# Attention on Trainium2: output in two fixed banks, projections in two banks, key and query norms as column matmuls

## The diff under test

Each output half has its own bank of two, and the chains alternate between the other two banks. The key norms of a head are made in one batch after its last key chain, the query norms after its last query chain: 16 matmuls of one column each take a 128x128 tile of the squares as weights against a column of ones, and leave the squared norms of 2048 positions as 128x16. VectorE takes the maximum of each row, multiplies the identity with it, and after both batches one matmul with a matrix of ones brings the row maxima to all partitions. Squares of queries are taken right after their eviction. The weight units are spread over the slots that aren't the last of a block. The factor on the bound goes from 1.005 to 1.01. Head 0 keeps its norms.

```diff
--- before.py
+++ after.py
...
@@ -37,14 +37,14 @@
 ST_SLOTS = 5 * NU
 TOT_AT = 5 * NU + 3
 QZ_FROM = TOT_AT + 3
-QZ_SLOTS = 14 * NU - QZ_FROM
 QZ_TAIL = NT
 QZ_MAIN = NWU - QZ_TAIL
 Q1_AT = (6, 8, 10, 12)
 Q1_PUT = ((0, 3), (1, 1), (1, 3), (2, 1))
 VST = 130
 O_TR_AT = {14: 0, 15: 1, 16: 2, 17: 3}
-NORM_AT = (7, 8, 9, 10, 13, 14, 16, 17)
+K_END = ((1, 2, 4, 5), (1, 3, 5, 7))
+NORM_AT = ((6, 12, 14), (8, 16, 17))
 
 
 def unit_parts(qb, p):
...
@@ -75,13 +75,29 @@
     return [4 * a + b] if b < 2 else [4 * a + 2, 4 * a + 3]
 
 
+def late(hd):
+
+    return 1 if hd >= 12 else 0
+
+
+STAT_AT = [j for j in range(ST_SLOTS) if j % NU not in LAST]
+QUANT_AT = [j for j in range(QZ_FROM, 14 * NU) if j % NU not in LAST]
+
+
+def spread(slots, count, j):
+
+    if j not in slots:
+        return range(0)
+    k = slots.index(j)
+    return range(count * k // len(slots), count * (k + 1) // len(slots))
+
+
 def stat_range(j):
-    return range(NWU * j // ST_SLOTS, NWU * (j + 1) // ST_SLOTS) if j < ST_SLOTS else range(0)
+    return spread(STAT_AT, NWU, j)
 
 
 def quant_range(j):
-    k = j - QZ_FROM
-    return range(QZ_MAIN * k // QZ_SLOTS, QZ_MAIN * (k + 1) // QZ_SLOTS) if 0 <= k < QZ_SLOTS else range(0)
+    return spread(QUANT_AT, QZ_MAIN, j)
 
 
 def build_core():
...
@@ -209,11 +227,11 @@
     S2 = [PSA[:, 0:1024], PSA[:, 1024:2048]]
     BANK = ([PSA[:, i * 512:(i + 1) * 512] for i in range(4)]
             + [PSB[:, i * 512:(i + 1) * 512] for i in range(4)])
-    PROJ = BANK[7]
+    PROJ = [BANK[6], BANK[7]]
 
     def o_bank(k):
 
-        return BANK[4 + k % 3]
+        return BANK[4 + k % 2]
 
     def o_view(k):
         return o_bank(k)[:, 0:258].rearrange("p (s f) -> p s f", f=129)
...
@@ -554,15 +575,40 @@
             e.tensor_tensor(out=sq[idx % 4][:], in0=src[:, r * 512:(r + 1) * 512],
                             in1=src[:, r * 512:(r + 1) * 512], op=ALU.mult).then_inc(sq_done, 1)
 
-        def norm_reduce(idx, h, n, bank):
+        def norm_reduce(idx, n, bank):
             e.wait_ge(norm_mm, idx + 1)
-            e.tensor_reduce(out=nrm[:, 8 * h + n:8 * h + n + 1], in_=bank, axis=AX,
-                            op=ALU.max).then_inc(norm_max, 1)
+            e.tensor_reduce(out=nrm[:, n:n + 1], in_=bank, axis=AX, op=ALU.max).then_inc(norm_max, 1)
+
+        def square_of(h, kq, r):
+
+            if r == 0:
+                e.wait_ge(col_mm, 2 * (h - 1) + kq)
+            src = (qh if kq else kh)[h % 2]
+            e.tensor_tensor(out=sq[r][:], in0=src[:, r * 512:(r + 1) * 512],
+                            in1=src[:, r * 512:(r + 1) * 512], op=ALU.mult).then_inc(sq_done, 1)
+
+        def col_reduce(h, kq):
+
+            e.wait_ge(col_mm, 2 * (h - 1) + kq + 1)
+            e.tensor_reduce(out=kqm[:, kq:kq + 1], in_=PROJ[1][:, 0:16], axis=AX, op=ALU.max)
+            e.drain()
+            if h >= 2:
+                e.wait_ge(bc_mm, h - 1)
+            e.tensor_scalar(out=dg[:, kq * 128:(kq + 1) * 128], in0=ident[:], scalar1=kqm[:, kq:kq + 1],
+                            scalar2=None, op0=ALU.mult).then_inc(col_max, 1)
+
+        def cap_of_next(h):
+            e.wait_ge(bc_mm, h)
+            e.tensor_reduce(out=nmx[:, 2 * h:2 * h + 2],
+                            in_=PROJ[0][:, 0:256].rearrange("p (a b) -> p a b", b=128), axis=AX, op=ALU.max)
+            e.drain()
+            e.tensor_tensor(out=cap[:, h:h + 1], in0=nmx[:, 2 * h:2 * h + 1], in1=nmx[:, 2 * h + 1:2 * h + 2],
+                            op=ALU.mult).then_inc(cap_done, 1)
 
         def cap_of(h):
             e.drain()
             e.tensor_reduce(out=nmx[:, 2 * h:2 * h + 2],
-                            in_=nrm[:, 8 * h:8 * h + 8].rearrange("p (a b) -> p a b", b=4), axis=AX, op=ALU.max)
+                            in_=nrm[:].rearrange("p (a b) -> p a b", b=4), axis=AX, op=ALU.max)
             e.drain()
             e.tensor_tensor(out=cap[:, h:h + 1], in0=nmx[:, 2 * h:2 * h + 1], in1=nmx[:, 2 * h + 1:2 * h + 2],
                             op=ALU.mult).then_inc(cap_done, 1)
...
@@ -637,7 +683,7 @@
             v_out(0, t, BANK[4 + t % 2])
             if t % 4 == 1:
                 for n in range(2):
-                    norm_reduce(2 * (t // 4) + n, 0, 4 * n + t // 4, BANK[6 + n])
+                    norm_reduce(2 * (t // 4) + n, 4 * n + t // 4, BANK[6 + n])
             if t % 4 == 3 and t + 1 < NT:
                 qk0_out(t // 4 + 1)
         cap_of(0)
...
@@ -648,34 +694,33 @@
             for i, (qb, p) in enumerate(UNITS):
                 g = hd * NU + i
                 hq = 4 * hd + qb
-                if hd + 1 < H and i - 1 in NORM_AT:
-                    n = NORM_AT.index(i - 1)
-                    norm_reduce(norm_index(hd + 1, n), hd + 1, n, o_bank(2 * hq + 2))
-                    if n == 7:
-                        cap_of(hd + 1)
                 if i in FIRST and hq >= 1:
                     o_out(hq - 1, 1)
                 if i in LAST:
                     o_out(hq, 0)
+                if hd + 1 < H:
+                    for kq in range(2):
+                        if i - 1 == NORM_AT[late(hd)][kq]:
+                            col_reduce(hd + 1, kq)
+                    if i - 1 == NORM_AT[late(hd)][2]:
+                        cap_of_next(hd + 1)
+                    if i - 1 in K_END[late(hd)]:
+                        r = K_END[late(hd)].index(i - 1)
+                        e.wait_ge(k_evac, kq_index(hd + 1, r) + 1)
+                        square_of(hd + 1, 0, r)
                 for c in fill_halves(hd, i):
                     if c % 2 == 1 and 8 <= c < 16:
-                        q_out(hd + 1, (c - 8) // 2, PROJ)
+                        q_out(hd + 1, (c - 8) // 2, PROJ[c // 2 % 2])
+                        e.drain()
+                        square_of(hd + 1, 1, (c - 8) // 2)
                     elif c % 2 == 1 and c >= 16:
-                        v_out(hd // 4 + 1, 4 * (hd % 4) + (c - 16) // 2, PROJ)
-                if hd + 1 < H and i + 1 in NORM_AT:
-                    n = NORM_AT.index(i + 1)
-                    if n < 4:
-                        e.wait_ge(k_evac, kq_index(hd + 1, n) + 1)
-                        square(norm_index(hd + 1, n), kh[(hd + 1) % 2], n)
-                    else:
-                        e.drain()
-                        square(norm_index(hd + 1, n), qh[(hd + 1) % 2], n - 4)
+                        v_out(hd // 4 + 1, 4 * (hd % 4) + (c - 16) // 2, PROJ[c // 2 % 2])
                 for u in stat_range(g):
                     stat_unit(u)
                 if g == ST_SLOTS:
                     weight_sums()
                 if g == TOT_AT + 1:
-                    thresholds(o_bank(2 * hq + 2))
+                    thresholds(PROJ[1])
                 for u in quant_range(g):
                     quant_unit(u)
         o_out(4 * H - 1, 1)
...
@@ -837,7 +882,7 @@
             e.drain()
             e.activation(out=negC[:, h:h + 1], in_=negC[:, h:h + 1], func=ACT.Exp, bias=0.0, scale=0.5)
             e.drain()
-            e.activation(out=negC[:, h:h + 1], in_=negC[:, h:h + 1], func=ACT.Relu, bias=c60_t[:], scale=1.005)
+            e.activation(out=negC[:, h:h + 1], in_=negC[:, h:h + 1], func=ACT.Relu, bias=c60_t[:], scale=1.01)
             e.drain()
             e.activation(out=negC[:, h:h + 1], in_=negC[:, h:h + 1], func=ACT.Identity, bias=0.0, scale=-1.0)
             e.drain()
...
@@ -881,7 +926,7 @@
                     exp_unit(g + 1)
                 for c in fill_halves(hd, i):
                     if c % 2 == 1 and c < 8:
-                        k_out(hd + 1, c // 2, PROJ)
+                        k_out(hd + 1, c // 2, PROJ[c // 2 % 2])
                 if hd == H - 1 and i in O_TR_AT:
                     otr_out(*divmod(O_TR_AT[i], 2))
                 if i == 18 and hd < 15:
...
@@ -1049,16 +1094,10 @@
             e.wait_ge(exp_done, g + 1)
             if g == 0:
                 e.wait_ge(v_evac, NT)
-            if i == 0:
-                e.wait_ge(norm_max, norm_index(hd, 7) + 1)
-            if i in FIRST and qb == 3 and hd + 1 < H:
-                e.wait_ge(norm_max, norm_index(hd + 1, 3) + 1)
-            if g == QZ_FROM:
-                e.wait_ge(th_done, 1)
             for half in range(2):
                 k = 2 * hq + half
-                if i in FIRST and k >= 3:
-                    e.wait_ge(o_evac, k - 2)
+                if i in FIRST and k >= 2:
+                    e.wait_ge(o_evac, k - 1)
                 for kt, q0, n, off in unit_parts(qb, p):
                     for s in range(max(2 * half, q0 // 128), 2 * half + 2):
                         mm = e.matmul(o_view(k)[:, s % 2, :],
...
@@ -1067,47 +1106,77 @@
                                       start=(kt == 0 and s % 2 == 0), stop=(kt == 4 * qb + s and s % 2 == 1))
             mm.then_inc(pv_mm, 1)
 
-        def proj_free(hd, c):
-
-            if c == 0 and hd == 0:
+        def chain_evac(hd, m):
+
+            if m < 4:
```

(89 more changed lines are left out.)

## What the kernel has to compute

```python
def attn(X):                                  # 16 heads of 128, S = D = 2048
    scale = 1.0 / sqrt(sqrt(128))
    Q = (X @ Wq.T + bq).reshape(B, S, H, 128) * scale
    K = (X @ Wk.T + bk).reshape(B, S, H, 128) * scale
    V = (X @ Wv.T + bv).reshape(B, S, H, 128)
    scores = where(causal, einsum('bqhd,bkhd->bhqk', Q, K), -inf)
    return einsum('bhqk,bkhd->bqhd', softmax(scores), V).reshape(B, S, D) @ Wo.T + bo

def ffn(h):                                   # I = 4096
    # act_quant: rows to int8 by their largest magnitude
    # weight_quant: s = mean|w|; clip(round(w / s), -1, 1) * s
    h = square(relu(act_quant(h) @ weight_quant(w_up).T))
    return act_quant(h) @ weight_quant(w_down).T

x = x + layernorm(attn(layernorm(x)))
x = x + layernorm(ffn(layernorm(x)))
```

## Where the time went without the edit

| | |
|---|---|
| median of 3 runs | 2338.65 us (2334.95 to 2339.22) |
| profiled execution | 2334.52 us, span 2333.0 us |
| TensorE matmuls busy | 2180.1 us, 93% |
| VectorE busy | 1306.2 us, 56% |
| ScalarE busy | 732.3 us, 31% |
| DMA | 348.36 MB, mean 149 GB/s |
| attention output matmuls (L1064), first to last start | 145.7 to 1151.6 us |
| norm matmuls (L981) | 128, first to last start 61.5 to 1119.0 us |
| norm reductions (L559) | 128 of 682 ns |
| exponentials (L851) | 320 of 985 ns |

### Its profile

How to read it: one execution, slowest core, us unless ns; L and a number is a source line. 1 busy time by engine, 2 the same in 40 slices (tenths; PEclk the granted TensorE clock), 3 DMA queues, 4 the chain that set the end, 5 groups by cost and what they waited for, 6 DMA issues and landing times.

```text
span 2333.0 us, 35521 instructions; the slowest of 8 cores (2318.7 to 2333.0 us)
## 1 busy us (share of the span) xinstructions
PE 2180.1 (93%) x12674; PEld 1087.2 (47%) x12674; DVE 1306.2 (56%) x2080; ACT 732.3 (31%) x913; POOL 165.3 (7%) x284
## 2 busy tenths in 40 slices
PE   3999999799998999888899999999999999999998
PEld 2544444354444444444444444454445444544443
DVE  4637777556666666674267883564256425642503
ACT  4623333233333333344532331222122112211211
POOL 0000000000000000000101010000000000000000
PEclk9999999899999999999999999999999999999999
DMA  9477687946557464865545554223422332233221
GB/s 239 134 164 245 198 242 221 225 146 166 150 149 180 146 172 142 202 183 125 163 156 178 197 193 153 73 94 122 146 73 98 124 141 73 91 116 137 73 73 73
DMA packets 102330, 348.36 MB, mean 149 GB/s; under 512 B 11632, under 2 KB 28048, under 8 KB 95888
## 3 DMA queue, kind: packets, MB, share of 16 engines
q1 hardware_dynamic: 64512, 201.36, 26.9%
q0 software_dynamic: 37648, 144.74, 23.0%
HBM read 329.27 MB, written 50.33 MB: 163 GB/s over the span
## 4 chain that ended last, share of the span: by engine, by line
PE 78%; DMA 8%; DVE 5%; issue 4%; DVEq 3%; ACT 2%; ACTq 0%; SPq 0%; POOL 0%; POOLq 0%
PE psB L965 15%; PE psA L1231 14%; PE psA L1212 12%; PE psB L974 8%; PE psB L1212 7%; DMA wbuf<-wffl 6%; PE psA L1176 6%; PE psB L1231 5%; PE psB L1064 3%; PE psA L1039 3%; PE psB L1176 2%; PE psT L1149 2%; PE psB L981 1%; ACT kh L831 1%; DVEq L581 1%
## 5 line engine op out<-in xcount | busy, mean ns | idle before, releaser
L851 ACT ACTIVATE pt<-psA,negC 128x1024 bf16<-128x1024 f32 (+1 forms) x320 | 313.5, 985 | 511.3 <-PE psA L1039 316.7
L1231 PE MATMUL psA<-wst,q2fm 128*128 128x512 fp8e4 x1536 | 336.6, 379 | 0.0
L1212 PE MATMUL psA<-wst,q1fm 128*128 128x512 fp8e4 x1280 | 280.2, 379 | 0.0
L965 PE MATMUL psB<-y_fm,wk 128*128 128x512 bf16 x1024 | 241.0, 383 | 30.3 <-ACT kh L831 11.0
L965 PE MATMUL psB<-y_fm,wq 128*128 128x512 bf16 x1024 | 244.9, 388 | 13.6 <-ACT kh L831 6.6
L974 PE MATMUL psB<-wv,y_fm 128*128 128x512 bf16 x1024 | 238.8, 379 | 7.6 <-DVE qh L548 5.9
L1231 PEld LDWEIGHTS psA<-wst,q2fm 128*128 128x128 bf16 x1536 | 149.2, 98 | 175.1
L1212 PEld LDWEIGHTS psA<-wst,q1fm 128*128 128x128 bf16 x1280 | 125.1, 98 | 150.1
L1064 PEld LDWEIGHTS psB<-vg,pt 128*128 128x128 bf16 x2176 | 150.0, 99 | 85.5 <-issue 16.3
L1064 PE MATMUL psB<-vg,pt 128*128 128x129 bf16 x2176 | 177.7, 222 | 9.2 <-ACT pt L851 9.0
L572 DVE TENSOR_REDUCE wst_c<-wbuf 128x1 f32<-128x1024 f32 x128 | 153.6, 1213 | 54.1 <-DMA wbuf<-wffl 53.7
(11 more groups left out here) (119 smaller groups left out, 2167.2 us busy)
## 6 DMA issues: line engine op xcount, KB each, us to landing
wbuf<-wffl SPq DMA_DIRECT2D x256, 512.0 KB, 5.2
wst<-t_sp POOLq DMA_DIRECT2D x128, 512.0 KB, 4.5
xt<-x SPq DMA_DIRECT2D x16, 1024.0 KB, 12.9
t_sp<-tq SPq DMA_DIRECT2D x128, 128.0 KB, 3.0
xr<-x POOLq DMA_DIRECT2D x16, 1024.0 KB, 7.1
out<-hb SPq DMA_DIRECT2D x16, 1024.0 KB, 4.6
wk<-wkl POOLq DMA_DIRECT2D x16, 512.0 KB, 10.0
wq<-wql POOLq DMA_DIRECT2D x16, 512.0 KB, 9.3
```

What stands on the lines that cost most here:

```text
L851: e.activation(out=p_t[g % 3][:, 0:w], in_=S2[g % 2][:, 0:w], func=ACT.Exp, bias=negC[:, hd:hd + 1], scale=1.0).then_inc(exp_done, 1)
L965: mm = e.matmul(bank, w[:, c * 128:(c + 1) * 128], y1_fm[:, c * S + r * 512:c * S + (r + 1) * 512], start=(c == 0), stop=(c == DC - 1))
L1212: mm = e.matmul(ffn_bank(gu), q1fm[:, c * 512 + t * 128:c * 512 + (t + 1) * 128], wslice(si, c % 8), start=(c == 0), stop=(c == DC - 1))
L1231: mm = e.matmul(ffn_bank(gu), q2fm[c // 16][:, (c % 16) * 512 + t * 128:(c % 16) * 512 + (t + 1) * 128], wslice(si, c % 8), start=(c == 0) ...
```

## Expected

TensorE was taken to bound the attention stage. Waits and clock, 55 - 10 + 3 + 8 - 5 = 51 us, plus 10 us for drained pipelines gave 61 us less: 2278 us, range 2245 to 2308.

## Measured

The kernel now needs 3.6% less time.

The changed kernel takes 2254.25 us in the median, against 2337.39 us for the kernel before beside it. The ratio is 0.9642, with a 95% interval from 0.9623 to 0.9661, so the kernel is about 83 us faster. In some executions of any of these kernels the cores of one die show a lower clock and take some per cent longer; the ratios leave these executions out, while the medians in us are over all. The profiled spans are 2333.0 and 2254.5 us, 78.5 us apart.

The account below looks back on a forecast made before the run.

Parts of the forecast that it names:

- TensorE bounds the stage and its short waits can be won: Attention stage: TensorE is busy 93% of the whole span, its idle time mostly short waits for VectorE and ScalarE.
- The size of the waits: TensorE in attention: of 62.3 us of norm and eviction waits, some 55 us go and about 10 us return.
- a second bank gives each eviction the time of a chain: Key, query and value chains: a second projection bank gives evictions a whole chain of time; their waits were 16.5 and 10.3 us.
- Whose waits they were: Norm matmuls waited 35.5 us for the previous norm's reduction; chains waited 16.5 us for key and 10.3 us for value evictions.
- keep them few: VectorE's queue: squares and column reductions behind weight units bring about 10 us of new waits; slots without quantising limit them.
- The price of the column matmuls: Norms of heads 1 to 15: 480 one-column matmuls at 82 ns, about 39 us, plus broadcasts about 4; saves some 3 us.
- The clock: Granted clock in attention: the first stall, around 440 us, stays; dips like the second end, giving 8 us back.
- The dip that was to end: Clock of 0.83 from 1000 to 1020 us, TensorE 76% busy; ending such dips was put at 8 us.
- kept by the DMA-bound weight statistics: First five heads: the DMA-bound weight statistics keep part of the gain, perhaps 5 us.
- emptied pipelines: Around each norm: shorter waits that TensorE spends with its pipeline drained, another 10 us to be gained.
- The strongest way to the other side: Bare 98 ns weight loads per one-column matmul, late VectorE partners, output blocks waiting in two banks: about 2355 us; slower 0.04.

## Afterwards

### Why the prediction was right, and which of its steps missed

The measured outcome, 2254.25 us against 2337.39 us, has one main cause: the second projection bank, together with a VectorE queue that is kept free ahead of each output eviction that the two remaining output banks need at once. All kernels in this table have column norms, which the old banks keep in the spare output bank and the new ones in the projection banks; it gives the ratio to the time before.

| | weight units in all slots | none in a block's last slot |
|---|---|---|
| one projection bank, three output banks | 0.9952 | 0.9915 |
| two projection banks, two output banks | 0.9812 | 0.9642 |

The new banks give 1.4% in the left column and 2.7% in the right one. The free last slots give 0.4% with the old banks, which is not resolved, and 1.7% with the new ones; the difference of these two gains, 1.3% with an uncertainty of some 0.8% from the four intervals, is narrowly resolved. From corner to corner, banks and slots give 3.1% of the whole 3.6%. Put into the kernel before alone, the free slots gave nothing (1.0025, interval 0.9988 to 1.0063), and column norms alone gave 0.5%. The free slots are thus worth something only where two output banks need the evictions in time.

**TensorE bounds the stage and its short waits can be won: right.** It was idle for 98.1 us of 1007 us there, and for 51.6 us of 928 us after; the stages behind took 1181.4 and 1181.8 us.

**The size of the waits: right in the net, by luck in its parts.** The forecast was 55 us gone and 10 us back, so 45 us. The named waits fell from 95.2 to 52.1 us, which is 43 us. But 78.5 us went (43.8 us for the old norms, and of the chains' 41.1 us for evictions all but 6.4), and 32.3 us came new: 14.7 us for output evictions, and 17.6 us for the reductions of the column norms. Another 3 us came in the small waits. The two misses cancel. The forecast that a second bank gives each eviction the time of a chain held. For the keys the old waits had been short, 46 of at most 0.7 us, close to the 0.78 us of a ScalarE eviction that the next chain needed done in the same bank.

**Whose waits they were: wrong.** The prediction counted the 35.5 us before norm matmuls as a cost of the norms. With the norms taken out of the kernel before, it got only 1.2% faster (0.2 to 2.2%), and the waits of TensorE stayed at 94.6 us against 95.2 us: they moved to the projection bank. VectorE is late by the weight unit ahead of the result, and the lateness shows wherever TensorE next depends on it. With the weight units of the kernel before pressed into fewer slots, the waits for its norm reductions grew from 38.1 to 45.6 us. With weight units in all slots of the changed kernel an output eviction of 0.58 us ran only after a quantising unit of 2.03 us, and TensorE was idle for 1.70 us. The Trainium skill, "TensorE: Matmul & The Clock Gate", the specification table at its head, states that VectorE's queue is strictly first in, first out. The trace agrees with that: the eviction began at 633.04 us, behind the unit that had begun at 630.95 us.

**The free last slots "keep them few": right in kind, far too small in weight.** They were a side remark and are worth 40 us of the 83 with the new banks. The remaining waits for output evictions are 14.7 us; without the free slots they were 46.4 us.

**The price of the column matmuls: missed, by 22 us of busy time.** The prediction took 82 ns each from the output matmuls of 129 columns, so 39 us. They took 17.5 us for 480, 36 ns each. So the work of the norms fell from 46.7 to 21.6 us, by 25 us, where 3 us were expected. In the account of the rows this mis-sized term is what makes the time lower than forecast. No run shows its worth alone in the new banks; with the old banks column norms gave 11 us in all.

**The clock: missed.** The forecast was 8 us back. Its mean over the stage is 0.98 in both kernels. The stall near 430 us stays, as forecast, with the clock at 0.92 and 0.84 and the DMA engines at a share of 1.03 and 1.01; from 400 to 450 us VectorE waits 24.9 us in nine waits for the feed-forward weights. The dip that was to end, 0.83 from 1000 to 1020 us, isn't in that stretch any more, but one of 0.83 now stands from 905 to 925 us, with the DMA engines at 1.02.

**The sum.** The forecast was 2278 us with a range of 2245 to 2308 us, which holds the measured 2254.25 us; the gain was 83 us where 61 were forecast. The forecast had 45 us of waits, 3 of work, 8 of clock, 5 kept by the DMA-bound weight statistics, and 10 for emptied pipelines. In the stage it was 43 us of named waits, 25 us of norm matmuls, and 11 us that the rows don't name (7 us of busy and 3 us of idle time), together 79 us; whether these 11 us are the emptied pipelines no run shows. That the whole lies near the forecast is in part luck, as the terms' misses offset each other. The strongest way to the other side had two parts. Bare weight loads of 98 ns did not come: 16 of them took 0.56 us. Output blocks that wait in their two banks came in part: 14.7 us, and 46.4 us with weight units in all slots.

What stays open: the second projection bank, the loss of the third output bank and the move of the norms into the projection banks were not separated, since there are only eight banks and four hold scores. The old norms in the new banks were not tried, so what column norms are worth in the final layout isn't known; leaving out all norms there brought 0.6%, uncertain by nearly as much. The forecast of 5 us kept by the DMA-bound weight statistics was not tested alone.

### What to carry to other kernels

A wait put down to one producer is not the price of that producer. When an in-order engine serves many short evictions and long filler work, ask what is late and by how much; removing one waiting place moves the wait to the next. Win twice at once: give each frequent result a second buffer, and place the filler so that it is never ahead of the result whose buffer is needed soonest.

### What the runs showed that was not expected

A matmul of one column with its own 128x128 weights is cheap in a batch. Sixteen of them are two lines of the timeline (start us, us, engine, what; from the changed kernel with weight units in all slots):

```profile
634.16 0.56 PEld L1146 LDWEIGHTS psB<-ones_bf,sq 128*128 128x128 bf16 x16
634.19 0.62 PE L1146 MATMUL psB<-ones_bf,sq 128*128 128x1 bf16 x16
```

A weight load lasts 98 ns by itself, but 16 in a row took 0.56 us, so one begins every 35 ns or less. For the largest of 2048 sums over partitions, squares as the weights are thus cheaper than squares as the moving operand: 32 such matmuls and a broadcast take 21.6 / 15 = 1.4 us a head, where eight of 512 columns took 46.7 / 15 = 3.1 us. And the free slots lost nothing although the same weight work was pressed into fewer slots: VectorE is busy for 584 us of the stage with weight units in all slots and for 583 us in the changed kernel, 61% and 63% of it.
